# First pair's norms taken with both sequences side by side, and new order tables for rounds 1 to 4

**Trace summary.** One profiled execution on the slowest core, in us unless ns is written; L12 is line 12 of the kernel. 1 busy time (PEld: TensorE's weight loads), 2 busy tenths in 40 slices (PEclk: granted clock), 3 DMA queues, 4 the chain that ended last, 5 costly groups with the idle time before them and its releaser, 6 DMA issues.

```text
span 708.9 us, 10460 instructions
## 1 busy us (share of the span) xinstructions
PE 601.6 (85%) x3728; PEld 418.8 (59%) x3728; DVE 501.4 (71%) x1664; ACT 234.2 (33%) x561; POOL 196.6 (28%) x272
## 2 busy tenths in 40 slices
PE   5353878986899999997899999998799999688994
PEld 2232434455476666665656676666556777478773
DVE  0546548788767768879887679789875547976474
ACT  2222642225733541170443522452323313036000
POOL 1322033223351522204523331123533201324011
PEclk9655889997879999999999999999889999979998
DMA  5100001000001000000000000000000000000000
GB/s 210 44 0 1 0 1 45 0 1 1 1 0 45 1 1 1 1 1 23 2 21 1 1 1 1 1 12 11 23 1 1 2 1 1 22 23 1 1 22 22
DMA packets 8150, 9.74 MB, mean 14 GB/s; under 512 B 306, under 2 KB 6308, under 8 KB 8100
## 3 DMA queue, kind: packets, MB, share of 16 engines
q1 hardware_dynamic: 8100, 9.09, 4.0%
HBM read 6.03 MB, written 3.06 MB: 13 GB/s over the span
## 4 chain that ended last, share of the span: by engine, by line
PE 47%; DVE 21%; issue 3%; ACT 3%; POOL 1%; POOLq 0%; ACTq 0%; DVEq 0%
PE PS L646 5%; PE PS L798 4%; PE PS L800 4%; PE PS L799 4%; PE PS L753 3%; PE PS L673 3%; PE PS L668 3%; PE PS L589 2%; DVE kept L1317 2%; PE PS L754 2%; PE PS L755 2%; PE PS L776 2%; DVE acc L1317 2%; PE PS L482 2%; DVE ntm L1015 2%
## 5 line engine op out<-in xcount | busy, mean ns | idle before, releaser
L798 PE MATMUL PS<-w_hi,h_hi 128*125 128x512 f32 x192 | 84.0, 438 | 19.0 <-DVE acc L1317 19.0
L1317 DVE SCALAR_TENSOR_TENSOR kept<-PS,comb,kept 125x128 f32<-125x128 f32 x192 | 65.8, 343 | 18.3 <-PE PS L800 18.3
L799 PE MATMUL PS<-w_lo,h_hi 128*125 128x512 f32 x192 | 77.2, 402 | 0.0
L800 PE MATMUL PS<-w_hi,h_lo 128*125 128x512 f32 x192 | 77.1, 402 | 0.0
L1123 DVE TENSOR_TENSOR sm<-PS,weights 125x500 f32<-125x500 f32 x96 | 60.3, 670 | 13.6 <-PE PS L646 13.0
L753 PE MATMUL PS<-f_hi,w_hi 128*128 128x250 f32 x192 | 62.9, 327 | 7.8 <-DVE h_shared L1289 6.3
L646 PE MATMUL PS<-q_own,k 64*125 64x500 f32 x192 | 58.2, 659 | 5.2 <-DVE sm L1123 3.9
L798 PEld LDWEIGHTS PS<-w_hi,h_hi 128*125 128x125 f32 x192 | 36.3, 189 | 41.2 <-DVE acc L1317 32.7
L1015 DVE TENSOR_SCALAR ntm<-PS,mv,rstd 125x128 f32<-125x128 f32 x144 | 48.0, 402 | 14.7 <-POOL rstd L372 14.4
L370 POOL TENSOR_TENSOR ve<-mv,weights 125x6 f32<-125x6 f32 x24 | 4.8, 198 | 193.1 <-DVE mv L1006 193.1
L408 POOL TENSOR_TENSOR q_own<-q,weights 128x500 f32<-128x500 f32 x48 | 49.7, 1048 | 29.7 <-PE PS L646 29.7
(11 more groups left out here) (153 smaller groups left out, 1278.4 us busy)
## 6 DMA issues: line engine op xcount, KB each, us to landing
x<-x_cm SPq DMA_DIRECT2D x8, 375.0 KB, 3.7
out<-kept SPq DMA_DIRECT2D x8, 312.5 KB
kept<-wsplit SPq DMA_DIRECT2D x4, 384.0 KB, 7.7
weights<-wpack SPq DMA_DIRECT2D x1, 884.0 KB, 6.6
out<-kept SPq DMA_DIRECT2D x8, 61.5 KB
weights<-wpack SPq DMA_DIRECT2D x1, 456.0 KB, 3.7
q_own<-wpack SPq DMA_DIRECT2D x2, 4.5 KB
```

The source lines that it names most:

```text
L798: mm(dst, hi, part("expert_out", 0, col, col + BANK), start=hh == 0, stop=False)
L799: mm(dst, hi, part("expert_out", 1, col, col + BANK), start=False, stop=False)
L800: last = mm(dst, lo, part("expert_out", 0, col, col + BANK), start=False, stop=hh == 1)
L1317: V.scalar_tensor_tensor(dst, src, share, dst, ALU.mult, ALU.add).then_inc(S["acc"], 1)
```

**Old kernel.**

| what | before |
|---|---|
| median of 3 runs | 712.55 us (711.58 to 713.51) |
| the profiled execution's own time | 710.65 us |
| its span in the profile | 708.9 us, 10460 instructions |
| busy share PE / PEld / DVE / ACT / POOL | 85% / 59% / 71% / 33% / 28% |
| mean granted clock of PE | 0.919 of full speed |
| chain that ended last, by engine | PE 47%, DVE 21%, issue 3%, ACT 3%, POOL 1% |
| loads of a function table on ACT | 25, of 1283 ns each |

**Reference program.**

```python
h = silu(conv1d(xt, w_compress, b_compress)); h = silu(conv1d(h, w_main, b_main, padding=1))
y = layer_norm(conv1d(h, w_expand, b_expand) + identity, g_conv_norm, b_conv_norm)     # norm "y"
y = layer_norm(gelu(y @ w_ff1.T + b_ff1) @ w_ff2.T + b_ff2 + y, g_ff_norm, b_ff_norm)  # norm "z"
h = sliding max of 3 tokens over y                                                     # "pool0", "pool1"
n = (h - mean(h)) / sqrt(var(h) + 1e-5)                                                # norm "h"
q, k = (elu(q) + 1) / 4, elu(k) + 1      # heads, from n: Exp
lambdas = 0.9 + 0.1 * sigmoid(n @ decay_w.T + decay_b); cum = clip(cumsum(log(lambdas)), -50, 50)   # Exp, Ln, Exp
h = h + rms_norm(out(linear_attention(q, k, v, cum)))
f = layer_norm(layernorm(h)); gates = softmax of expert logits (Exp), top 2 of the chosen group
h = h + shared_out(silu(a) * b) + sum_e comb[:, e] * expert_e(silu(a) * b)             # Silu
```

**Modification.** A new function gives the order of the three steps of a norm. For pair 0 both sequences take each step one after the other (tm0, tm1, norm0, norm1, cm0, cm1); for later pairs the order stays as it was. All engines use it. The order tables of rounds 1 to 4 are replaced by others, of the same length and with the same number of each letter.

```diff
+def norm_order(p):
+    parts = ("tm", "norm", "cm")
+    if p == 0:
+        return [(part, s) for part in parts for s in range(2)]
+    return [(part, s) for s in range(2) for part in parts]
 ORDERS = [
     "A" * 38,
-    ("BABAABAABBABBAABABBABAABABABABBBAABBBBBABBBAABABBABBBBAAABBBABBAAAAAAAAAABBABBBA"),
-    ("ACCBCBCACABCCBCBCCACBCBACBBCCACACACBCACBBACABCCACBCABACCCAACABCCBBBACCAACABACBBCABBBABCABBCBCCACABAC"
-     "ABACABBBCCBCCBACACCBCCAACBCBACBACBBA"),
       ... (round 3 the same as round 2)
-    ("CBCBCBBBBBCBBBCBBCBBBCCCCCBBBCCCCCBBCBCBCBCCCCBBCCBBCBCCCBCCBCCCCCCCCCBCCCCBBBCCCCBCCBCCBCCBCBCBBB"),
+    ("ABABABBABBBABBABBAABABBBAABBABABABBABBABABABBBABAAABBAABBBAABBAABBABAAABABABAAABAA"),
+    ("CABCBCACCBCBCBCACBACBCACBCCCACBACACBCCACBBACACCBBACBACCABCCABBCACABBACBCAAABCBBBABCBBCBCABACACBBCABB"
+     "CCBACBACABACAACACCAACACBCBACCACBBCCB"),
       ... (round 3 the same as round 2)
+    ("CBCBBCBBBCBCBBCBCBBCBCBCBCBCBCBCCBCBCCBCBCBCCBCBCCBBCBCCBCCCBCCCCBCCCCCBCCCCBCBCCBCCBCCBCCBCBBBCCB"),
     "C" * 56,
 ]
 # vector engine, stage A; y, z and h alike, and tensor, scalar engine in the same form
-                for s in range(2):
-                    statistics(0, s)
-                    yield f"y_tm{s}"
-                    normalise(0, s)
-                    yield f"y_norm{s}"
-                    yield f"y_cm{s}"
+                for part, s in norm_order(p):
+                    if part == "tm":
+                        statistics(0, s)
+                    if part == "norm":
+                        normalise(0, s)
+                    yield f"y_{part}{s}"
```

More of the change, by code:

```diff
@@ L116 @@
     "A" * 38,
-    ("BABAABAABBABBAABABBABAABABABABBBAABBBBBABBBAABABBABBBBAAABBBABBAAAAAAAAAABBABBBA"),
-    ("ACCBCBCACABCCBCBCCACBCBACBBCCACACACBCACBBACABCCACBCABACCCAACABCCBBBACCAACABACBBCABBBABCABBCBCCACABAC"
-     "ABACABBBCCBCCBACACCBCCAACBCBACBACBBA"),
-    ("ACCBCBCACABCCBCBCCACBCBACBBCCACACACBCACBBACABCCACBCABACCCAACABCCBBBACCAACABACBBCABBBABCABBCBCCACABAC"
-     "ABACABBBCCBCCBACACCBCCAACBCBACBACBBA"),
-    ("CBCBCBBBBBCBBBCBBCBBBCCCCCBBBCCCCCBBCBCBCBCCCCBBCCBBCBCCCBCCBCCCCCCCCCBCCCCBBBCCCCBCCBCCBCCBCBCBBB"),
+    ("ABABABBABBBABBABBAABABBBAABBABABABBABBABABBBABAAABBAABBBAABBAABBABAAABABABAAABAA"),
+    ("CABCBCACCBCBCBCACBACBCACBCCCACBACACBCCACBBACACCBBACBACCABCCABBCACABBACBCAAABCBBBABCBBCBCABACACBBCABB"
+     "CCBACBACABACAACACCAACACBCBACCACBBCCB"),
+    ("CABCBCACCBCBCBCACBACBCACBCCCACBACACBCCACBBACACCBBACBACCABCCABBCACABBACBCAAABCBBBABCBBCBCABACACBBCABB"
+     "CCBACBACABACAACACCAACACBCBACCACBBCCB"),
+    ("CBCBBCBBBCBCBBCBCBBCBCBCBCBCBCBCCBCBCCBCBCBCCBCBCCBBCBCCBCCCBCCCCBCCCCCBCCCCBCBCCBCCBCCBCCBCBBBCCB"),
     "C" * 56,
@@ L516, in a_stage @@
                     yield f"expand{c}"
-                for s in range(2):
-                    for c in range(NCH):
-                        pe.wait_ge(*(after("y_ready", p, c + 1) if s and not wide else after("r1_ready", p, 4)))
-                        to_tm(r, s, c, a_bank(p, s, c)).then_inc(S["pe_t"], 1)
-                    yield f"y_tm{s}"
-                    yield f"y_norm{s}"
-                    for c in range(NCH):
-                        pe.wait_ge(*after("norm", p, sc(s, c) + 1))
-                        to_cm(ntm, s, c, a_bank(p, s, c)).then_inc(S["pe_back"], 1)
-                    yield f"y_cm{s}"
+                for part, s in norm_order(p):
+                    if part == "tm":
+                        for c in range(NCH):
+                            pe.wait_ge(*(after("y_ready", p, c + 1) if s and not wide else after("r1_ready", p, 4)))
+                            to_tm(r, s, c, a_bank(p, s, c)).then_inc(S["pe_t"], 1)
+                    if part == "cm":
+                        for c in range(NCH):
+                            pe.wait_ge(*after("norm", p, sc(s, c) + 1))
+                            to_cm(ntm, s, c, a_bank(p, s, c)).then_inc(S["pe_back"], 1)
+                    yield f"y_{part}{s}"
                 pe.wait_ge(*after("y_ready", p, 4))
@@ L547, in a_stage @@
                     yield f"ff2{c}"
[L549 to L558, removed]
+                for part, s in norm_order(p):
+                    if part == "tm":
+                        for c in range(NCH):
+                            pe.wait_ge(*(after("z_ready", p, c + 1) if s and not wide else after("r2_ready", p, 4)))
+                            to_tm(r, s, c, a_bank(p, s, c)).then_inc(S["pe_t"], 1)
+                    if part == "cm":
+                        for c in range(NCH):
+                            pe.wait_ge(*after("norm", p, 4 + sc(s, c) + 1))
+                            to_cm(ntm, s, c, a_bank(p, s, c)).then_inc(S["pe_back"], 1)
+                    yield f"z_{part}{s}"
@@ L559, in a_stage @@
                 yield "pool0"
                 yield "pool1"
[L562 to L575, removed]
+                for part, s in norm_order(p):
+                    if part == "tm":
+                        pe.wait_ge(*after("pooled", p, 2 * s + 2))
+                        for c in range(NCH):
+                            if wide:
+                                pe.wait_ge(*after("z_ready", p, sc(s, c) + 1))
+                            else:
+                                pe.wait_ge(*(after("n3_ready", p, c + 1) if s else after("z_ready", p, c + 3)))
+                            to_tm(h, s, c, a_bank(p, s, c)).then_inc(S["pe_t"], 1)
+                    if part == "cm":
+                        for c in range(NCH):
+                            pe.wait_ge(*after("norm", p, 8 + sc(s, c) + 1))
+                            to_cm(ntm, s, c, a_bank(p, s, c)).then_inc(S["pe_back"], 1)
+                    yield f"h_{part}{s}"
@@ L835, in a_stage @@
                 yield "expand1"
[L836 to L843, removed]
+                for part, s in norm_order(p):
+                    if part == "cm":
+                        for c in range(NCH):
+                            act.wait_ge(*after("pe_back", p, sc(s, c) + 1))
+                            A(y[s][:, cols(c)], PS[:, a_bank(p, s, c), 0:CH], ACT.Identity,
+                              bias=vec("conv_b"), scale=vec("conv_g")).then_inc(S["y_ready"], 1)
+                    yield f"y_{part}{s}"
                 for c in range(NCH):
@@ L849, in a_stage @@
                 yield "ff21"
[L850 to L857, removed]
+                for part, s in norm_order(p):
+                    if part == "cm":
+                        for c in range(NCH):
+                            act.wait_ge(*after("pe_back", p, 4 + sc(s, c) + 1))
+                            A(z[s][:, cols(c)], PS[:, a_bank(p, s, c), 0:CH], ACT.Identity,
+                              bias=vec("ff_b"), scale=vec("ff_g")).then_inc(S["z_ready"], 1)
+                    yield f"z_{part}{s}"
@@ L858, in a_stage @@
                 yield "pool0"
                 yield "pool1"
[L860 to L874, removed]
+                for part, s in norm_order(p):
+                    if part == "tm":
+                        if p >= 3:
+                            act.wait_ge(stored, (p - 2) * STORES)
+                        if p == 1:
+                            act.wait_ge(w_low, len(staged))
+                        for c in range(NCH):
+                            act.wait_ge(*after("stats", p, 8 + sc(s, c) + 1))
+                            A(kept[p % 3][s][0:TOK, c * TPC:(c + 1) * TPC, :], tm_bank(a_bank(p, s, c)),
+                              ACT.Identity).then_inc(S["h_copied"], 1)
+                    if part == "cm":
+                        for c in range(NCH):
+                            act.wait_ge(*after("pe_back", p, 8 + sc(s, c) + 1))
+                            A(n3[s][:, cols(c)], PS[:, a_bank(p, s, c), 0:CH],
+                              ACT.Identity).then_inc(S["n3_ready"], 1)
+                    yield f"h_{part}{s}"
@@ L1040, in a_stage @@
                     yield f"ff2{c}"
[L1041 to L1046, removed]
+                for part, s in norm_order(p):
+                    if part == "tm":
+                        statistics(1, s)
+                    if part == "norm":
+                        normalise(1, s)
+                    yield f"z_{part}{s}"
                 for s in range(2):
@@ L1056, in a_stage @@
                     yield f"pool{s}"
[L1057 to L1062, removed]
+                for part, s in norm_order(p):
+                    if part == "tm":
+                        statistics(2, s)
+                    if part == "norm":
+                        normalise(2, s)
+                    yield f"h_{part}{s}"
                 if p == 0:
```

**Estimate beforehand.** Round 0 was taken as bound by stage A's latency chain for pair 0, with PE leaving some room in round 1 and little in round 2. 712.5 - 15 (norms) - 2 (tables) gave 695.5 us, range 685 to 705 us.

**After the run.** Change in run time: -6.4%.

The kernel with the change took 666.08 us (median, 664.95 to 668.17), beside 712.07 us for the kernel before, measured with it. The ratio is 0.9357, 95% interval 0.9326 to 0.9388: 46 us less, where 17 us less was forecast and 685 us was the lower end of the range.

A forecast was written before the change was run, and what follows sets the result against it.

The forecast's parts named there:

- The norms of the first pair: Round 0, pair 0: statistics of sequence 1 fill the wait for the first power, 5.1 us less per norm, about 15 us.
- Table loads: Gelu step still comes before the round's last Silu units, so the 1283 ns reload stays; no table loads saved.
- The order tables: New tables leave work unchanged and only change how well waits are filled: 2 us gain, several microseconds of doubt either side.
- The rival named in the prediction: Tables put a waiting step ahead of ready PE work in four rounds, 5 us each, ending at 717 us; slower: 0.04.

**Why the prediction was wrong in size and right in direction.**

The main cause of the measured outcome is the new order of steps, above all in the second part (the last 69 of 136 letters) of rounds 2 and 3. With the old letters put back there alone the kernel took 683.13 us, 17 us more than the 666.08 us of the whole change; the old table back in round 1 alone cost 6 us, and in round 4 alone 0.8 us. The norms side by side alone brought the kernel from 712.55 us to 695.73 us. About 6 us of the 29.65 us that the tables are worth beside the norms are left to no part: the first parts of rounds 2 and 3 were not run alone, the parts need not add up, and the ratios are known only to about 0.005, or 4 us.

**The norms of the first pair.** The prediction reckoned that the second sequence's statistics fill the wait for the first power, 5.1 us for each of three norms, 15 us in all. That was right: 12.86 us became 7.56 us in the first norm, 15.9 us over the three, and 17 us by the medians with the new norm order alone (11 to 20 us by the interval of its ratio).

**Table loads.** The prediction counted letters and expected no load of a function table to be saved. That was right, 25 before and 25 after, all of 1283 ns. The tables did not win by sparing ACT a switch.

**The order tables.** This is the step that failed: the prediction gave them 2 us because PE was busy 82.78 of 100 us in round 1, "some room", and 97.11 of 100 us in round 2, which "leaves little either way". They were worth 30 us. Three things were wrong in it.

First, the share of one window was taken for a whole round. The stretch it came from was a dense one. Over the whole periods from a unit of stage C in round 2 to the same unit in round 3, and on to the same in round 4, cut alike in both traces, PE had been idle 11.28 us of 151.53 us and 9.95 us of 152.56 us; after the change 4.74 us of 143.24 us and 4.04 us of 138.76 us. The table of waits puts much of the idle time before the expert units: PE waited 5.4 us for DVE to clear their bank in the second period, and 1.3 us after the change.

Second, PE's busy time was taken for a fixed amount of work. Over the span it fell by 13.5 us, with the same 3728 matmuls, beside 30.1 us less idle time. In the two periods it fell by 1.75 us and 7.89 us; of the second figure about 1.8 us are one step of stage B that stands on the other side of the cut, so some 6.1 us are for the same matmuls. Part of this is the clock. The levels are 1.2 and 2.4 GHz, so a mean of 0.96 over 152.56 us is 12.2 us at the lower level, and 0.99 over 138.76 us is 2.8 us; the difference of 9.4 us, at half speed, is worth at most about 4.7 us. The rest was not taken apart. The drops stand behind the holes: at the start of round 4 before the change PE was busy 1.07 of 2 us with the clock at 0.98, and 2.00 of the next 2 us with the clock at 0.50. The Trainium skill says in "Perfetto Trace Analysis", under Identifying the Most-Contended Engine, that the share of time that matmuls are busy is not a good measure of how close a kernel is to its roofline. The trace agrees that it is no ceiling: PE was busy 142.61 of 152.56 us (93%) in the second period, and for the same matmuls the period became some 8% shorter, more than its 7% of idle time.

Third, the effect of an order was judged by load and not by neighbours. Each engine takes its instructions in the order of the table and holds back ready work behind a step that waits. Two steps of different stages swapped between the same two C units make PE and DVE wait for each other in turn: with the transposes of stage B ahead of the normalisation of stage A, DVE stood 2.23 us for PE, and PE then 1.97 us for DVE; in the new table these are 0.32 us and nothing. With the new places kept and only such neighbours put in a plain order (stage B's steps first) the kernel took 680.97 us, 15 us more than with the new table. With stage B's steps alone moved to their new places it took 712.23 us, and with stage A's alone 700.89 us, both far over the 683.13 us with neither moved; both of these tables had a plain order of neighbours too, so the two causes are not separated in them. Six orders of the same instructions in the second part of rounds 2 and 3 lie 46 us apart, and they rank as PE's idle time over the two periods together does, from 8.8 to 43.2 us. Against the slowest of them, with the same matmuls, PE was idle 34.4 us less in the two periods and busy 14.4 us less.

**What fell on the way.** Our first theory was that DVE sets the pace at the end of a round and that stage B's tail need only start earlier. DVE is indeed busy 31.48 of the last 33.50 us of round 3 before the change, but moving stage B's steps alone cost 29 us. With the old tables, the new norm order and 2.06 us less DVE work a pair the kernel took 693.35 us against 695.73 us with all of that work, too little beside its spread to tell. Also, a cut of the traces by the ends of rounds gave 8.4 us to round 4's own table, and the kernel with that table put back shows 0.8 us: round 4 had been slow with what round 3 left it.

**The rival named in the prediction**, tables that put a waiting step ahead of ready work in each round and so cost 20 us, names a mechanism that the experiments show, with the other sign: against the new tables it is the other orders that hold ready work back, as the swapped neighbours do. For the old tables themselves this is argued from PE's longer waits (5.4 us for the bank of the expert units in the second period, 1.3 us after); which of their steps stood ahead of ready work was not followed.

**What to carry to other kernels.**

Where several stages share in-order engines by a fixed interleaving, judge a new order by PE's idle time and by pairs of neighbours (who waits for whom with ready work behind it), not by the engine's busy share: with the same instructions, six orders lay between 666 and 712 us. Do not expect a gain from moving one stage's steps alone: here either stage's, moved without the other's and with its neighbours in a plain order, cost 18 to 29 us. To see which part of a table is worth what, cut both traces at a unit that both tables reach with the same counts, check that the stretches hold the same number of matmuls, and put the old letters back part by part, since a round can be slow with what the round before left it.

**What the runs showed of the hardware that was not expected.**

The same expert matmul (128x512) has a row of 0.39 us at the full clock and of 0.63 us in a stretch at the lower one, 1.6 times as long. Rows of matmuls overlap, and from start to start it is 0.23 us against 0.43 us, nearly twice as long (457.76 to 457.99 us and 467.31 to 467.74 us, with stage B's steps alone moved). So the time of a row understates what the lower clock costs.

In the same run PE waited 3.50 us before 464.22 us. In windows of 2 us from 460 us on, PE was busy 0.72, 0.00 and 1.78 us, and the granted clock was 1.00, 0.54 and 0.50: it fell during the wait, and the work behind the wait ran at the lower level. Over the 10 us from 460 us the clock was 0.66.
